# Expert tiles loaded through transposing DMAs, activation copies on VectorE

## The chip, the cores and the metric

The kernel runs on 1 core of one Trainium2 chip. The metric is the time of one execution on the device in microseconds (us). Time before: 687.04 us, the median of 3 runs (685.41 to 687.38).

## The reference, cut to what matters

The program is one transformer block on 8 sequences of 512 tokens with 256 features: a linear attention with a decaying scan, then a mixture of experts. The change lies in the second half:

```python
x = L0_attn_x
x = x + attention(layernorm(x))
xf = layernorm(x)                                   # 4096 tokens x 256
logits = xf @ router_w.T + router_b                 # 32 experts
top_vals, top_idx = top_k(logits, 4)
rw = softmax(top_vals) * 1.8                        # the shares
g = silu(xf @ gate_w[e].T); u = xf @ up_w[e].T      # 192 wide
routed = sum over the 4 chosen e of rw * ((g * u) @ down_w[e].T)
shared = (silu(xf @ shared_gate_w.T) * (xf @ shared_up_w.T)) @ shared_down_w.T
out = x + routed + shared
```

## The kernel before, in words

**First half (to about 250 us).** For each of the 8 sequences the kernel does the attention and the routing, and TensorE transposes the weights of the experts beside it. Every normalized token is written to DRAM as one row of 544 half-precision words (`xrow`): 256 high halves, 256 low halves of the same numbers, and a tail of 32 words with the token's number, its 4 shares and its 4 experts. The high and low halves make up for half precision: each product is taken as high x high + high x low + low x high.

**Listing.** POOL writes each row to the lists of its 4 experts (`xlist`) with indirect DMAs, 128 in all (`list_rows`, L589). The last 49 are issued beside the shared tiles, with a pace set by `x_turned`, the count of tiles whose x has been transposed (L585). SP fetches the rows for them (`load_list`, L441).

**Tiles.** After that one loop runs over 191 tiles of 128 rows: first 32 tiles of the shared expert (`NT`), in the order of the tokens, then 159 tiles of the experts' lists, whose place and expert are read from tables at run time. The loop is written out by hand for each engine; each function below is called for one value of t after the other, and inside it the order of the lines is the engine's order of work:

- SP (`load_tile`, L398): waits until the buffer of tile t-7 is free, then fetches 128 rows into one of `XG` = 7 buffers, six tiles ahead (L405 shared, 128 KB; L413 routed, 136 KB with the tail). The first 7 are fetched in the last step of the first half, ahead of the store of `x1` (L461). On the same queue stand the list fetches, the late experts' weights (`load_late`, L396), and the stores of the shared outputs (L506).
- TensorE (`pe_tile`, L1210): gate/up products of tile t, 6 matmuls of 384 columns (L1221); x transposes of tile t+1, 4 of 128 columns (`turn_in`, L1192); activation transposes of tile t-1, 3 of 128 columns (L1243); down projection of tile t-2, 5 matmuls of 256 columns (L1252).
- VectorE (`dve_tile`, L1058): copies the transposed x of tile t+1 from PSUM to SBUF (`turn_out`, L1045); multiplies gate and up of tile t (L1067); picks token number and share of tile t+1 from the rows' tail (`share_pick`, L1053, L1054); makes the low half of the activation (L1086, L1087). In the shared tiles it also makes low halves of the late weights (L1095).
- ACT (`act_tile`, L659): silu (L666); copies the transposed activation of tile t-1 from PSUM to SBUF (L670); makes its high half for tile t (L673); scales the output of tile t-2 by the share into one of `ROUND` = 4 buffers (L682; L684 for shared tiles), once the store or scatter of four tiles earlier has landed.
- POOL (L636 to L642): once listing is over, one accumulating indirect DMA per routed tile, which adds 128 output rows of 1 KB to the tokens' rows in DRAM. There are `ACCS` = 3 accumulators in turn, and a scatter waits for the landing of the one three tiles back (L640).

**End.** From about 640 us on the three accumulators are loaded, summed by VectorE and stored (L515, L1103, L1105, L518).

Of the kernel before, what the change touches and what calls it, by code (L numbers as in the profile page):

```python
# [5 lines left out]
def moe_block(nc, x, w_qkv, w_out, decay_param, router_w, router_b, gate_w, up_w, down_w,  # L6
# [37 lines left out]
    ID_AT, SHARE_AT, EXP_AT = 2 * H, 2 * H + 8, 2 * H + 16  # L44
# [5 lines left out]
    with ctx:  # L50
# [17 lines left out]
        xlist_e = xlist.rearrange("(e c) w -> e c w", c=CAP)  # L68
        pad_block = nc.dram_tensor("pad_scratch", [P, ROW // 2], f32, kind="Internal").ap()
# [70 lines left out]
        xg = [words.bitcast(f16) for words in xg_words]  # L140
        xT = [carve(H).bitcast(f16).rearrange("p (s c t) -> p s c t", s=2, c=HC) for _ in range(2)]
# [40 lines left out]
        shares = payload[:, :, SHARE_AT // 2 - H:SHARE_AT // 2 - H + K]  # L182
        row_experts = payload[:, :, EXP_AT // 2 - H:EXP_AT // 2 - H + K]
# [17 lines left out]
        psX = [psT[0][:, 0:H].bitcast(f16), psT[1][:, 0:H].bitcast(f16)]  # L201
# [66 lines left out]
        xg_loaded = [sem(f"xg_loaded{c}") for c in range(XG)]  # L268
        y_kept = [sem(f"y_kept{c}") for c in range(ROUND)]
        y_stored = [sem(f"y_stored{c}") for c in range(ROUND)]  # L270
        x_turned, xT_done, share_picked, token_copied = sem("x_turned"), sem("xT_done"), sem("share_picked"), sem("token_copied")
# [17 lines left out]
        def a_tile(t):  # L289
            return 0 <= t < TILES  # L290
# [80 lines left out]

        IN_LAST_PASS = STAGES * PARTS
# [9 lines left out]
        def _(sp):  # L382
# [15 lines left out]
            def load_tile(t):  # L398
                c = t % XG
                if t >= XG:  # L400
                    sp.wait_ge(x_turned, t - XG + 1)
                    if routed_tile(t - XG):
                        sp.wait_ge(share_picked, t - XG - NT + 1)
                if shared_tile(t):
                    sp.dma_start(xg_words[c][:, 0:H], xrow_tiles[t][:, 0:H]).then_inc(xg_loaded[c], 16)  # L405
                else:
# [6 lines left out]
                    sp.dma_start(xg_words[c], xlist[bass.ds(row_of[t], P)]).then_inc(xg_loaded[c], 16)  # L413
# [17 lines left out]
            FIRST = XG  # L431
# [11 lines left out]
            def step(st):  # L443
# [7 lines left out]
                if b == NB:  # L451
# [5 lines left out]
                    for t in range(FIRST):  # L457
                        load_tile(t)
# [26 lines left out]
                if st.after:  # L485
                    sp.wait_ge(prep_transposed, 9 * b + 9)
                    load_expert(sp, b + 1, 2)
                if b == 0:
# [39 lines left out]
        def _(pool):  # L528
# [29 lines left out]
            nc.gpsimd.iota(pad_row[:, ID_AT // 2:ID_AT // 2 + 1].bitcast(i32), [[0, 1]], base=T, channel_multiplier=1).then_inc(pads_made, 1)  # L558
# [21 lines left out]
            def list_rows(a, z, paced=False):  # L580

                for n in range(a, z):
                    j = n // K
                    if paced:
                        pool.wait_ge(x_turned, (n - a) // 2 + 2)  # L585
# [60 lines left out]
        def _(act):  # L646
# [12 lines left out]
            def act_tile(t):  # L659
# [7 lines left out]
                if a_tile(t - 1):  # L667
                    u = (t - 1) % 2
                    act.wait_ge(a_turned, t)
# [765 lines left out]
```

## Time and profile before

| what | value |
|---|---|
| median of 3 runs | 687.04 us (685.41 to 687.38) |
| the profiled execution, its own time | 686.94 us |
| its span, first to last instruction | 684.9 us |
| granted TensorE clock, mean over the span | 0.954 of full speed |
| busy in the span: TensorE, its weight loads, VectorE, ACT, POOL | 87%, 61%, 70%, 68%, 64% |
| DMA moved, mean | 140.41 MB, 205 GB/s |

How to read it: times in the rows are microseconds from the start of the span. PE is TensorE's matmuls, PEld its weight loads, which overlap them; DVE is VectorE, SPq the DMA queue that SyncE issues. Matmuls are pipelined and overlap, so a busy TensorE is not TensorE at its peak. The chain that ended last is followed back from the last instruction: at each step to what released it, or to the instruction before it on its engine. "idle <- releaser" tells how long an engine stood still before an instruction and what ended that; "issue" is time in which it waited for nothing that the profile shows.

### The profile page before, as it was taken

What the parts mean: (1) busy time and instruction counts of PE and PEld (TensorE: products, weight loads), DVE (VectorE), ACT (ScalarE), POOL (GpSimd) and SP (SyncE); (2) the same over time, 40 slices, a digit from 0 to 9 for tenths busy, and PEclk for the clock granted to TensorE, in tenths of its full rate; (3) what the DMA queues carried; (4) which work ended last, traced back from release to release, by engine and by line L of the source; (5) the groups of instructions that cost most, each with busy time, mean ns of one, the idle gap of its engine ahead of it and who ended that gap; (6) DMA issues with size and microseconds to landing.
All of it is one profiled execution on the core that took longest, in us unless ns stands there. A gap on an engine that the chain in (4) does not pass through costs nothing.

```text
span 684.9 us, 15755 instructions
## 1 busy us (share of the span) xinstructions
PE 597.1 (87%) x4797; PEld 416.6 (61%) x4797; DVE 478.4 (70%) x1894; ACT 462.6 (68%) x1118; POOL 438.2 (64%) x367
## 2 busy tenths in 40 slices
PE   3999998999999889995999999999999999999000
PEld 2476674665765647773777777777777777776000
DVE  2377996999989798773666666666666666666163
ACT  2667757776775447993788887888778888888000
POOL 3022267877778657773478887878888878888200
PEclk9999999999999999997999999999999999999555
DMA  9945778887784778994588887888788889886799
GB/s 289 340 130 169 212 235 252 286 269 236 251 268 157 260 258 269 340 333 144 129 144 132 145 151 138 142 143 145 143 144 136 147 140 144 142 142 84 214 411 386
DMA packets 122419, 140.41 MB, mean 205 GB/s; under 512 B 23586, under 2 KB 111170, under 8 KB 121794
## 3 DMA queue, kind: packets, MB, share of 16 engines
q1 hardware_dynamic: 89776, 97.29, 46.7%
q0 software_dynamic: 29040, 38.68, 31.8%
q10 hardware_dynamic: 3522, 3.44, 1.7%
q8 instruction: 40, 0.66, 0.4%
q14 instruction: 41, 0.34, 0.2%
HBM read 79.19 MB, written 64.89 MB: 210 GB/s over the span
## 4 chain that ended last, share of the span: by engine, by line
PE 65%; DVE 14%; DMA 5%; issue 4%; ACT 4%; POOL 3%; SPq 3%; POOLq 0%; ACTq 0%; DVEq 0%
PE psD L1252 14%; PE psK L1221 13%; PE psQ L1221 13%; PE psT L1192 6%; PE psK L1270 3%; SPq L515 3%; POOL xlist_scratch L589 2%; PE psT L1243 2%; PE psV L1243 2%; DMA W<-acc_scratch 2%; PE psQ L1270 2%; DVE W L882 2%; DMA acc_scratch<-arena 2%; PE psD L1314 2%; PE psV L1270 2%
## 5 line engine op out<-in xcount | busy, mean ns | idle before, releaser
L641 POOL DMA_INDIRECT acc_scratch<-arena x159 | 249.5, 1569 | 74.8 <-issue 41.6
L589 POOL DMA_INDIRECT xlist_scratch<-list_row,dest x128 | 134.0, 1047 | 41.6 <-issue 33.4
L1252 PE MATMUL psD<-W,arena 128*128 (+1 forms) x955 | 136.6, 274 | 0.0
L1045 DVE COPY arena<-psT 128x512 f16<-128x512 f16 x191 | 81.1, 425 | 70.7 <-PE psT L1192 70.7
L1221 PE MATMUL psK<-W,arena 128*128 (+1 forms) x576 | 110.3, 328 | 0.5 <-DVE arena L1045 0.5
L1221 PE MATMUL psQ<-W,arena 128*128 (+1 forms) x570 | 108.6, 327 | 0.1
L1252 PEld LDWEIGHTS psD<-W,arena 128*128 128x128 f16 x955 | 85.9, 98 | 7.1 <-ACT arena L670 0.3
L1192 PE MATMUL psT<-ident,arena 128*128 128x128 f16 x764 | 74.4, 220 | 6.1 <-DMA arena<-xlist_scratch 6.1
L1192 PEld LDWEIGHTS psT<-ident,arena 128*128 128x128 f16 x764 | 57.8, 98 | 33.6 <-DMA arena<-xlist_scratch 6.5
L673 ACT ACTIVATE arena<-arena 128x192 f16<-128x192 f32 x191 | 69.2, 362 | 12.4 <-DVE arena L1067 0.6
L682 ACT ACTIVATE arena<-psD,arena 128x256 f32<-128x256 f32 x159 | 72.8, 458 | 0.6 <-DMA acc_scratch<-arena 0.6
L1221 PEld LDWEIGHTS psK<-W,arena 128*128 128x128 f16 x576 | 50.8, 98 | 34.2 <-DVE arena L1045 1.1
L1086 DVE TENSOR_TENSOR arena<-arena 128x64 f16<-128x64 f32 x191 | 43.2, 226 | 40.4 <-ACT arena L673 39.6
L1221 PEld LDWEIGHTS psQ<-W,arena 128*128 128x128 f16 x570 | 50.4, 98 | 32.8 <-issue 0.5
L1087 DVE TENSOR_TENSOR arena<-arena 128x128 f16<-128x128 f32 x191 | 54.3, 285 | 0.0
L670 ACT ACTIVATE arena<-psT 128x384 f16<-128x384 f16 x95 | 46.7, 491 | 8.9 <-PE psT L1243 3.7
L670 ACT ACTIVATE arena<-psV 128x384 f16<-128x384 f16 x96 | 47.1, 491 | 7.1 <-PE psV L1243 1.9
L567 POOL TENSOR_TENSOR W<-W 128x512 f32<-128x512 f32 x16 | 20.4, 1274 | 44.3 <-DVE W L882 44.1
L666 ACT ACTIVATE arena<-psK 128x192 f32<-128x192 f32 x96 | 31.8, 331 | 23.7 <-PE psK L1221 23.7
L666 ACT ACTIVATE arena<-psQ 128x192 f32<-128x192 f32 x95 | 31.4, 330 | 20.3 <-PE psQ L1221 20.2
L728 ACT ACTIVATE W<-psT 128x384 f16<-128x384 f32 (+1 forms) x72 | 32.8, 534 | 12.7 <-PE psT L1152 12.7
L722 ACT ACTIVATE W<-psT 128x384 f16<-128x384 f32 (+1 forms) x72 | 32.6, 529 | 12.6 <-PE psT L1136 12.6
(174 smaller groups left out, 1086.7 us busy)
## 6 DMA issues: line engine op xcount, KB each, us to landing
arena<-xlist_scratch SPq DMA_DIRECT2D x159, 136.0 KB
W<-acc_scratch SPq DMA_DIRECT2D x24, 512.0 KB, 12.6
acc_scratch<-arena SPq DMA_DIRECT2D x16, 512.0 KB, 4.8
arena<-in_L_attn_x_dram SPq DMA_DIRECT2D x10, 512.0 KB, 5.6
arena<-in_L_ffn_down_w_dram SPq DMA_DIRECT2D x23, 192.0 KB, 3.1
xlist_scratch<-pad_scratch SPq DMA_DIRECT2D x32, 136.0 KB
list_row<-xrow_scratch SPq DMA_DIRECT2D x32, 136.0 KB
acc_scratch<-arena SPq DMA_DIRECT2D x33, 128.0 KB, 6.4
```

Source lines behind the costliest of these rows:

```text
L589: nc.gpsimd.indirect_dma_start(xlist[:, :], bass.IndirectOffsetOnAxis(ap=dest[:, n:n + 1], axis=0), list_row[j % LISTS][:, :], None).then_ ...
L641: nc.gpsimd.indirect_dma_start(acc[t % ACCS][:, :], bass.IndirectOffsetOnAxis(ap=token[:, (t - NT) % DEEP:(t - NT) % DEEP + 1], axis=0), y ...
L666: nc.scalar.activation(gate, psG[t % 2][:, 0:I], ACT.Silu, scale=1 / WS).then_inc(silu_done, 1)
L670: nc.scalar.activation(aT[u].rearrange("p n t -> p (n t)"), psA[u], ACT.Copy).then_inc(aT_done, 1)
L673: nc.scalar.activation(halves[t % 2][:, 0:I], act32[t % 2], ACT.Copy).then_inc(a_hi_done, 1)
L682: nc.scalar.activation(y_sb[(t - 2) % ROUND], psY[t % 2], ACT.Copy, scale=share[:, (t - 2 - NT) % DEEP:(t - 2 - NT) % DEEP + 1]).then_inc( ...
L1045: nc.vector.tensor_copy(xT[t % 2].rearrange("p s c t -> p (s c t)"), psX[t % 2]).then_inc(xT_done, 1)
L1087: nc.vector.tensor_tensor(both[:, 2 * P:3 * P], act32[t % 2][:, 0:P], both[:, 0:P], ALU.subtract).then_inc(a_split, 1)
L1192: last = nc.tensor.transpose(psX[t % 2][:, n * P:(n + 1) * P], xg[t % XG][:, n * P:(n + 1) * P], ident16[:, :])
L1221: last = nc.tensor.matmul(psG[t % 2][:, 0:GU], xT[t % 2][:, sx, h], weights(t, (2 * h + sw) * GU, GU), start=(n == 0), stop=(n == 3 * HC - 1))
L1252: last = nc.tensor.matmul(psY[u], aT[u][0:height, part], weights(t - 2, GUW + q * H, H, height), start=(n == 0), stop=(n == len(parts) - 1))
L1270: last = nc.tensor.matmul(dst[:, :], wqkv_sb[:, h, which * H + c * P:which * H + (c + 1) * P], xnT[:, h, :], start=(h == 0), stop=(h == HC ...
```

## The change

Rows arrive transposed: for each tile one `dma_start_transpose` writes the 512 half-precision words of 128 rows as four blocks of 128 x 128 into the tile's buffer, from which TensorE takes them directly. The four transposes on TensorE, their PSUM banks, and VectorE's copy fall away. A routed tile's tail (32 words a row, 8 KB) comes with a second, plain DMA into the rest of the buffer, with a semaphore of its own. Inside the tail, offsets are counted from its own start.

VectorE instead of ACT copies the transposed activation (`aT_out`), behind the product of gate and up; the share pick moves to the end of VectorE's tile. What waited for `x_turned` waits for `gu_ready`, the count of finished gate/up products: SP before it refills a buffer, POOL for the pace of its listing. Of the first 7 tile fetches 3 stay ahead of the store of `x1`, and 4 move to the end of that step. Three waits are added: TensorE for `a_done` before a gate/up product and for `y_done` before a down projection, ACT for `a_turned` before it writes the high half.

```diff
@@ -41,7 +41,7 @@
-    ID_AT, SHARE_AT, EXP_AT = 2 * H, 2 * H + 8, 2 * H + 16
+    ID_AT, SHARE_AT, EXP_AT = 0, 8, 16
@@ -66,6 +66,7 @@
+xlist16, xrow16 = xlist.bitcast(f16), xrow.bitcast(f16).rearrange("(j p) w -> j p w", p=P)
@@ -137,8 +138,8 @@
-xg = [words.bitcast(f16) for words in xg_words]
-xT = [carve(H).bitcast(f16).rearrange("p (s c t) -> p s c t", s=2, c=HC) for _ in range(2)]
+xT = [words[:, 0:H].bitcast(f16).rearrange("p (n t) -> p n t", t=P) for words in xg_words]
+tail = [words[:, H:ROW // 2] for words in xg_words]
@@ -179,8 +180,8 @@
-shares = payload[:, :, SHARE_AT // 2 - H:SHARE_AT // 2 - H + K]
-row_experts = payload[:, :, EXP_AT // 2 - H:EXP_AT // 2 - H + K]
+shares = payload[:, :, SHARE_AT // 2:SHARE_AT // 2 + K]
+row_experts = payload[:, :, EXP_AT // 2:EXP_AT // 2 + K]
@@ -198,7 +199,6 @@
-psX = [psT[0][:, 0:H].bitcast(f16), psT[1][:, 0:H].bitcast(f16)]
@@ -265,10 +265,11 @@
-xg_loaded = [sem(f"xg_loaded{c}") for c in range(XG)]
+xT_loaded = [sem(f"xT_loaded{c}") for c in range(XG)]
+tail_loaded = [sem(f"tail_loaded{c}") for c in range(XG)]
...
-x_turned, xT_done, share_picked, token_copied = sem("x_turned"), sem("xT_done"), sem("share_picked"), sem("token_copied")
+share_picked, token_copied = sem("share_picked"), sem("token_copied")
@@ -369,6 +370,10 @@
+def tails_in(t):
...
+    return 16 * len(range(t, NT - 1, -XG))
...
 def late_part(t):
@@ -398,11 +403,11 @@
     def load_tile(t):
...
-            sp.wait_ge(x_turned, t - XG + 1)
+            sp.wait_ge(gu_ready, t - XG + 1)
...
         if shared_tile(t):
-            sp.dma_start(xg_words[c][:, 0:H], xrow_tiles[t][:, 0:H]).then_inc(xg_loaded[c], 16)
+            sp.dma_start_transpose(xT[c], xrow16[t][:, 0:2 * H]).then_inc(xT_loaded[c], 16)
         else:
@@ -410,7 +415,8 @@
-            sp.dma_start(xg_words[c], xlist[bass.ds(row_of[t], P)]).then_inc(xg_loaded[c], 16)
+            sp.dma_start_transpose(xT[c], xlist16[bass.ds(row_of[t], P), 0:2 * H]).then_inc(xT_loaded[c], 16)
+            sp.dma_start(tail[c], xlist[bass.ds(row_of[t], P), H:ROW // 2]).then_inc(tail_loaded[c], 16)
@@ -428,7 +434,7 @@
-    FIRST = XG
+    FIRST, AT_ONCE = XG, 3
     def load_list(j):
@@ -454,7 +460,7 @@
-            for t in range(FIRST):
+            for t in range(AT_ONCE):
@@ -485,6 +491,9 @@
+        if b == NB:
+            for t in range(AT_ONCE, FIRST):
+                load_tile(t)
@@ -555,7 +564,7 @@
-    nc.gpsimd.iota(pad_row[:, ID_AT // 2:ID_AT // 2 + 1].bitcast(i32), [[0, 1]], base=T, channel_multiplier=1).then_inc(pads_made, 1)
+    nc.gpsimd.iota(pad_row[:, H + ID_AT // 2:H + ID_AT // 2 + 1].bitcast(i32), [[0, 1]], base=T, channel_multiplier=1).then_inc(pads_made, 1)
     def k_sum_product(b):
@@ -582,7 +591,7 @@
-                pool.wait_ge(x_turned, (n - a) // 2 + 2)
+                pool.wait_ge(gu_ready, (n - a) // 2 + 1)
@@ -664,12 +673,10 @@
-        if a_tile(t - 1):
-            u = (t - 1) % 2
-            act.wait_ge(a_turned, t)
-            nc.scalar.activation(aT[u].rearrange("p n t -> p (n t)"), psA[u], ACT.Copy).then_inc(aT_done, 1)
...
+            if t >= 2:
+                act.wait_ge(a_turned, t - 1)
@@ -1040,33 +1047,33 @@
-    def turn_out(t):
-        dve.wait_ge(x_turned, t + 1)
-        nc.vector.tensor_copy(xT[t % 2].rearrange("p s c t -> p (s c t)"), psX[t % 2]).then_inc(xT_done, 1)
+    def aT_out(t):
...
+        dve.wait_ge(a_turned, t + 1)
+        nc.vector.tensor_copy(aT[t % 2].rearrange("p n t -> p (n t)"), psA[t % 2]).then_inc(aT_done, 1)
...
     def share_pick(t):
...
-            came = xg[t % XG]
-            nc.vector.tensor_copy(token[:, n:n + 1], came[:, ID_AT:ID_AT + 2].bitcast(i32)).then_inc(token_copied, 1)
-            nc.vector.scalar_tensor_tensor(matched[:, n * K:(n + 1) * K], came[:, EXP_AT:EXP_AT + 2 * K].bitcast(f32), owner_all[:, t - NT:t - NT + 1],
-                                           came[:, SHARE_AT:SHARE_AT + 2 * K].bitcast(f32), ALU.is_equal, ALU.mult,
+            came = tail[t % XG]
+            dve.wait_ge(tail_loaded[t % XG], tails_in(t))
+            nc.vector.tensor_copy(token[:, n:n + 1], came[:, ID_AT // 2:ID_AT // 2 + 1].bitcast(i32)).then_inc(token_copied, 1)
+            nc.vector.scalar_tensor_tensor(matched[:, n * K:(n + 1) * K], came[:, EXP_AT // 2:EXP_AT // 2 + K], owner_all[:, t - NT:t - NT + 1],
+                                           came[:, SHARE_AT // 2:SHARE_AT // 2 + K], ALU.is_equal, ALU.mult,
...
     def dve_tile(t):
         if t == 0:
...
-            turn_out(0)
...
-        if a_tile(t + 1):
-            turn_out(t + 1)
...
-        if a_tile(t + 1):
-            share_pick(t + 1)
+        if a_tile(t - 1):
+            aT_out(t - 1)
         if t == 0:
@@ -1085,6 +1092,8 @@
+        if a_tile(t + 1):
+            share_pick(t + 1)
@@ -1185,13 +1194,6 @@
-    def turn_in(t):
...
-        pe.wait_ge(xg_loaded[t % XG], 16 * (t // XG + 1))
-        for n in range(2 * HC):
-            last = nc.tensor.transpose(psX[t % 2][:, n * P:(n + 1) * P], xg[t % XG][:, n * P:(n + 1) * P], ident16[:, :])
-        last.then_inc(x_turned, 1)
@@ -1209,16 +1211,17 @@
     def pe_tile(t):
         if t == 0:
-            turn_in(0)
...
-            pe.wait_ge(xT_done, t + 1)
+            pe.wait_ge(xT_loaded[t % XG], 16 * (t // XG + 1))
+            if t >= 2:
+                pe.wait_ge(a_done, t - 1)
...
-                    last = nc.tensor.matmul(psG[t % 2][:, 0:GU], xT[t % 2][:, sx, h], weights(t, (2 * h + sw) * GU, GU),
+                    last = nc.tensor.matmul(psG[t % 2][:, 0:GU], xT[t % XG][:, sx * HC + h], weights(t, (2 * h + sw) * GU, GU),
@@ -1227,8 +1230,6 @@
-        if a_tile(t + 1):
-            turn_in(t + 1)
         if t == 0:
@@ -1247,6 +1248,8 @@
+            if t >= 4:
+                pe.wait_ge(y_done, t - 3)
```

## Rows read from the trace of the kernel before

**Rows 1.** The page, part 4: chain that ended last, by engine, by line.

```profile
PE 65%; DVE 14%; DMA 5%; issue 4%; ACT 4%; POOL 3%; SPq 3%; POOLq 0%; ACTq 0%; DVEq 0%
PE psD L1252 14%; PE psK L1221 13%; PE psQ L1221 13%; PE psT L1192 6%; PE psK L1270 3%; SPq L515 3%; POOL xlist_scratch L589 2%; PE psT L1243 2%; PE psV L1243 2%; DMA W<-acc_scratch 2%; PE psQ L1270 2%; DVE W L882 2%; DMA acc_scratch<-arena 2%; PE psD L1314 2%; PE psV L1270 2%
```

**Rows 2.** Windows: length, busy us and count by engine, clock, DMA share, GB/s.

```profile
310.00:320.00 10.00, 3.89 (x38) 2.62 (x36) 2.05 (x6) 1.29 (x4) 3.90 (x4) 0.90 0.30 98
...
500.00:550.00 50.00, 50.00 (x468) 35.93 (x466) 34.23 (x182) 40.25 (x104) 40.46 (x27) 1.00 0.83 143
...
640.00:685.00 45.00, 0.00 (x0) 0.00 (x0) 19.59 (x16) 0.00 (x0) 0.00 (x0) 0.50 0.96 375
```

**Rows 3.** The chain in order of time, one routed tile: start, us, what.

```profile
451.83 0.22 PE psT L1192 x4
452.05 0.17 PE psV L1243 x3
452.22 0.55 PE psD L1252 x5
452.76 0.98 PE psK L1221 x6
```

**Rows 4.** Timeline of POOL's scatters, first and last: start, us, engine, line.

```profile
333.36 1.62 POOL L641 DMA_INDIRECT acc_scratch<-arena  x1 [18.44 <-ACT arena L682]
...
635.80 1.56 POOL L641 DMA_INDIRECT acc_scratch<-arena  x1 [0.31 <-issue]
637.66 1.56 POOL L641 DMA_INDIRECT acc_scratch<-arena  x1 [0.30 <-issue]
```

**Rows 5.** Waits of POOL: us in total, times, longest us.

```profile
POOL acc_scratch L641 <- DMA acc_scratch<-arena: 6.4, 15, 0.8
```

**Rows 6.** Timeline, from the first paced listing to the routed tiles' ramp.

```profile
250.56 1.15 PE L1221 MATMUL psK<-W,arena 128*128 128x384 f16 x6 [0.47 <-DVE arena L1045]
...
252.22 0.99 POOL L589 DMA_INDIRECT xlist_scratch<-list_row,dest  x1 [5.48 <-PE psT L1192]
...
301.13 0.45 SPq L441 DMA_DIRECT2D list_row<-xrow_scratch  x1
...
313.96 0.96 POOL L589 DMA_INDIRECT xlist_scratch<-list_row,dest  x1 [0.30 <-issue]
...
317.70 0.36 SPq L413 DMA_DIRECT2D arena<-xlist_scratch  x1
...
319.95 0.61 PE L1192 MATMUL psT<-ident,arena 128*128 128x128 f16 x4 [6.11 <-DMA arena<-xlist_scratch]
...
325.52 0.63 PE L1192 MATMUL psT<-ident,arena 128*128 128x128 f16 x4
```

**Rows 7.** Timeline of one routed tile from its products to its split.

```profile
502.63 1.14 PE L1221 MATMUL psK<-W,arena 128*128 x6
...
504.12 0.42 DVE L1045 COPY arena<-psT 128x512 f16<-128x512 f16 x1 [0.46 <-PE psT L1192]
...
504.46 0.35 DVE L1067 SCALAR_TENSOR_TENSOR arena<-psK,arena 128x192 f32<-128x192 f32 x1
...
505.38 0.29 DVE L1087 TENSOR_TENSOR arena<-arena 128x128 f16<-128x128 f32 x1
```

**Rows 8.** DMA queues and issues from 450 to 600 us: packets, MB, share; counts.

```profile
q0 software_dynamic: 11140, 10.14, 55.5%
q1 hardware_dynamic: 11232, 10.87, 27.7%
...
arena<-xlist_scratch SPq DMA_DIRECT2D x78, 136.0 KB
acc_scratch<-arena POOLq DMA_INDIRECT x79
```

**Rows 9.** SP's DMA issues of two lines: ns min/median/max, first and last start.

```profile
L413 SPq DMA_DIRECT2D arena<-xlist_scratch x159: 332/333/362, 317.7 to 616.5; - x159
...
L396 SPq DMA_DIRECT2D arena<-in_w_late_dram x27: 333/455/1330, 230.3 to 297.1; - x27
```

## Prediction, before the changed kernel ran

> **What bounds the kernel now.** I read the chain that ended last first: TensorE carries 65% of it, and its largest lines are the expert tiles' down projection (L1252) and gate/up products (L1221), with the x transposes (L1192) next at 6% [rows 1]. Then the windows, because the kernel has stages with different limits. From 320 to 634 us the routed tiles run; a stretch in their middle shows TensorE busy all 50 of 50 us at the full clock, POOL 40.46, ACT 40.25, VectorE 34.23 [rows 2]. Before it lies a hole: between 310 and 320 us TensorE works 3.89 us. After it, from 640 us on, TensorE does nothing and the DMA engines add up and store the result at 375 GB/s [rows 2]; the change doesn't touch that.
>
> One routed tile on the chain is 0.22 us of x transposes, 0.17 of activation transposes, 0.55 of down projection and 0.98 of gate/up: 1.92 us, back to back [rows 3]. The x transposes are therefore on the path, and without them TensorE needs 1.70 us.
>
> But POOL is just behind. Its accumulating scatter takes 1.56 us, and each next one starts 1.86 us after the last even where nothing holds it, as the last two show (635.80 and 637.66); the first starts at 333.36 [rows 4]. From first to last are 304.3 us for 158 steps, 1.926 each, so POOL has 0.06 us of slack per tile. The wait table says the same: in 15 of 159 scatters POOL was released by the landing of an earlier scatter, 6.4 us in all [rows 5]. What bounds the routed stage after the change is POOL, unless the new DMAs are worse.
>
> The hole before it has another cause. The rows are listed by 49 more indirect DMAs, the first at 252.22 and the last at 313.96, 1.29 us apart, and only then can SP fetch the first routed tile (317.70), which reaches TensorE at 319.95 after 6.11 us of idleness [rows 6]. Faster shared tiles only lengthen that hole.
>
> **The change, part by part.**
> *TensorE loses 4 transposes per tile* (191 tiles). In the 159 routed ones 0.22 us leaves the path; POOL's 1.86 lets only 1.926 - 1.863 = 0.063 of it through, times 158 = **-9.9 us**. The other 0.16 us turns into waiting: ACT and TensorE late, POOL never idle. In the 32 shared tiles the gain is hidden by the listing: nothing.
>
> *VectorE loses the x copy and gains the activation copy; ACT loses it.* The chain for one tile is now gate/up from 502.63 to 503.77, x copy from 504.12 to 504.54, gating from 504.46, split done at 505.67 [rows 7]: 1.90 us after the products end, and the x copy holds back the gating by about 0.3. Without it 1.6 to 1.7 us remain, against 1.70 us of TensorE work that covers it. The new copy (384 columns where the x copy had 512, so 0.32 to 0.42 us) falls while ACT makes the high half. Costed at nothing; if this cover is short, TensorE waits up to 0.1 us per tile, still under POOL's 1.86.
>
> *New waits.* VectorE waits for the tail's landing before it picks a share; queued behind it is the next tile's gating, and TensorE and ACT wait for that. TensorE waits for the gating two tiles back and the scaled output four back, ACT for the activation turn before it overwrites a half. All of these are older than what the engine has just finished, and the tail is fetched six tiles ahead: nothing. SP frees a buffer at the end of the products instead of the x transpose, up to 1.7 us later in a lead of six tiles: nothing, if loads land as now.
>
> *Start of the listing.* It waits for the first gate/up instead of the second x transpose. That product now starts at 250.56, and the first paced listing is 0.5 us after its end [rows 6]; freed of the turn and its copy it starts some 0.4 to 0.7 us earlier. Gain 0.3 to 1.2, I take **-0.9**, if the listing's inputs keep up: the last one is issued by SP at 301.13 [rows 6], 12.8 us ahead of the last listing.
>
> *Ramp after the hole.* TensorE comes back slow: four transposes take 0.61 and 0.63 us there [rows 6]. Three tiles enter before the first scatter, and the last two of their turns lie on the ramp: gain 0 to 3, I take **-1.5**. Against it, the first shared store queued behind the fetch on SP waits for a longer issue and one more DMA: **+0.5**, bounds 0.3 to 1.7. ACT, and the tiles behind it, wait for that store.
>
> *DMA engines.* Over 150 us of routed tiles the scatter queue holds 55.5% and the load queue 27.7% of 16 engines [rows 8]. Per tile that is 0.555 x 150 x 16 / 79 = 16.9 us and 0.277 x 150 x 16 / 78 = 8.5 us of engine time, together 25.4; POOL's pace offers 16 x 1.863 = 29.8. There is room for 4.4. No row shows a transposing DMA. From below, by bytes: 8.0 for its 128 KB and 0.5 for the 8 KB tail. From above, by packets at 8.5 us / 144 = 59 ns: 7.6 for the tail's 128 rows, 30 if the transpose splits rows into four blocks of 128 columns. I take 9 and 2.5, nearer the bytes because the rows read are the same 1 KB: 16.9 + 11.5 = 28.4, which fits closely.
>
> *SP.* Per routed tile it now issues one DMA in 0.33 us; among its other loads the longest issue was 1.33 [rows 9]. The second DMA costs 0.33, and 0.1 I allow for registers and waits, so 1.863 - 0.33 - 0.1 = 1.43 us is left for the transposing issue; between 0.33 and 1.33 it stays hidden, I take 0.5. Moved past each other: before the x1 store only 3 tile loads remain, and 4 now stand ahead of the late weights and a list fetch, 4 x 0.33 to 4 x 1.33 us. What ACT loses to late weights lies in the shared tiles, whose cover is the hole.
>
> The sum: -9.9 - 0.9 - 1.5 + 0.5 = -11.8. The profiled execution took 686.94 us (684.9 of span, 2.0 around it), 0.1 under the median of 687.04. So 675.1, I say **675**. The bounds of the three small terms put it between 673.1 and 678.4; with 2 us for the spread of the three runs, 671 to 680.
>
> **Rivals.**
> *A, slower: the DMA engines become the bound.* Place: the 16 engines in the routed stage. It decides once transpose and tail together take more than 12.9 us of engine time (8.5 + 4.4). For: shares of 55.5 and 27.7% [rows 8] and a new stream of small rows. Against: bytes hardly grow. With the tail at a packet's price and the transpose at its bytes, 16.9 + 7.6 + 8.0 = 32.5, 2.03 us per tile, +0.105 x 158 = +17, and with the 1.9 us of the start **702**. With both at packet price 3.4 us per tile, beyond 900.
>
> *B, nothing: the landing of the scatter takes the wait's place.* POOL waits for the scatter three tiles back, and in 15 cases that already released it [rows 5]. If busier engines stretch that landing by some 0.2 us, the 0.06 us per tile is eaten and only the 1.9 us at the start remain: **685**, just inside or outside what a measurement here tells from no change, 0.3% or 2.1 us. For: the fastest pace is no faster than what POOL shows now. Against: only a tenth of the scatters were held.
>
> *C, slower: transposing DMAs go one at a time.* Now a load's 2.24 us from issue (317.70) to TensorE (319.95) [rows 6] is hidden since six are in flight. If the crossbar, or SP's issue, takes them one after the other, a tile costs at least those 2.24 us: +0.314 x 158 = +50, less the start's 1.9 **735**. Against: loads of this size are issued in 0.33 us [rows 9] without waiting for a landing.
> The Trainium skill speaks for C: "VectorE: DVE Perf Modes", section "The three transpose paths", gives 390 ns for a 128x128 transpose on TensorE and 1309 ns through the DMA crossbar. On TensorE the trace differs: 0.22 us for four, 55 ns each [rows 3]. If a tile's four blocks took the page's 1309 ns each with nothing overlapped, an estimate of 5.2 us per tile would give about 1200 us; no row here shows it.
>
> **How the numbers follow.** Forecast 0.53, A 0.22, B 0.13, C 0.12. The forecast is faster; B is no change; A and C are slower: 0.53, 0.13, 0.34. A stands that high because 28.4 of 29.8 is tight; C is low as nothing in the rows suggests it. The range runs from 670 (the lower bounds and the spread, rounded) to 712, which holds B and A at its price with some room; C and A's far end are left out. The likeliest case alone has 671 to 680.
>
> **What would show it.** Right: L1192 and its copy gone, scatters 1.86 us apart from first to last with "issue" before them, TensorE busy below 95% in the routed stage, its idle time ended by ACT, first scatter near 331. A: DMA share above 0.95 there and TensorE released by the transposing loads. B: scatters still 1.92 apart, released by the DMA of earlier ones. C: SP's transposing DMA lasting over 1.4 us, or loads landing 2 us or more apart. The prediction is wrong if TensorE waits for x in the routed stage at all, or if scatters are over 1.9 us apart.

## The result, and the profile after

The changed kernel takes **746.29 us** (median of 9 runs, 743.35 to 749.37) against 686.97 (10 runs, 685.41 to 687.88) beside it: ratio 1.086, 95% interval 1.084 to 1.088. It is slower by 59 us; the forecast of 675 and its range up to 712 are both missed. The profiled execution took 750.69 us, 4.4 more than the median, with a span of 748.8 against 684.9 before; what follows is read from it.

The page's chain that ended last, by engine and by line, against [rows 1]:

```profile
SPq 34%; PE 17%; DMA 16%; DVE 14%; issue 10%; ACT 5%; POOL 3%; ACTq 0%; POOLq 0%; DVEq 0%
SPq L418 20%; SPq L419 8%; DMA acc_scratch<-arena 6%; DMA arena<-xlist_scratch 6%; PE psK L1273 3%; SPq L524 2%; PE psQ L1224 2%; DMA W<-acc_scratch 2%; PE psQ L1273 2%; PE psD L1317 1%; DVE W L889 1%; POOL xlist_scratch L598 1%; PE psK L1224 1%; DVE stats L817 1%; PE psD L1255 1%
```

TensorE fell from 65% to 17%. In its place stands SP's queue, with two lines of its own: L418 issues the transposing DMA of a routed tile and L419 its tail. (L410 is the transposing DMA of a shared tile.) Their issue records, nanoseconds min/median/max and first and last start, against [rows 9]:

```profile
L418 SPq DMA_TRANSPOSE arena<-xlist_scratch x159: 1188/1196/2797, 327.9 to 690.2; - x159
L419 SPq DMA_DIRECT2D arena<-xlist_scratch x159: 342/422/1509, 329.3 to 691.6; - x159
L410 SPq DMA_TRANSPOSE arena<-xrow_scratch x32: 1194/1242/2319, 233.4 to 315.4; - x32
```

One plain fetch cost SP 0.333 us; now a tile costs 1.196 + 0.422. The timeline of SP in the middle of the stage shows what that makes of its cycle:

```profile
501.64 1.19 SPq L418 DMA_TRANSPOSE arena<-xlist_scratch  x1
503.03 0.42 SPq L419 DMA_DIRECT2D arena<-xlist_scratch  x1
503.65 1.24 SPq L418 DMA_TRANSPOSE arena<-xlist_scratch  x1
...
507.81 2.71 SPq L418 DMA_TRANSPOSE arena<-xlist_scratch  x1
...
512.73 0.42 SPq L419 DMA_DIRECT2D arena<-xlist_scratch  x1
514.14 1.21 SPq L418 DMA_TRANSPOSE arena<-xlist_scratch  x1
```

From 501.64 to 503.65 are 2.01 us: 1.19 + 0.42 and 0.40 of register work and gaps. That is the floor. Every eighth tile SP also reads the next row numbers (512.73 to 514.14 is 1.41, where 0.62 is usual), and now and then one issue lasts 2.7 us. From the first L418 to the last are 362.3 us for 158 steps, **2.29 us each**, of which the mean issue is 1.27 and the mean tail 0.47. Nothing but its own work holds SP there. Its wait table has these lines from 330 to 690 us, 3.0 us in all (L393 reads the row numbers); before the change it waited 186.2 us in 147 tiles for a free buffer (that line is in the section on why the prediction was wrong):

```profile
SPq L393 <- PE psK L1224: 1.8, 3, 0.8
SPq L393 <- PE psQ L1224: 0.9, 2, 0.5
SPq L418 <- PE psQ L1224: 0.3, 1, 0.3
```

POOL's scatters follow, against 333.36 and 637.66 in [rows 4]:

```profile
354.21 1.62 POOL L650 DMA_INDIRECT acc_scratch<-arena  x1 [29.03 <-ACT arena L689]
...
700.57 1.56 POOL L650 DMA_INDIRECT acc_scratch<-arena  x1 [0.30 <-issue]
```

So the 63.9 us between the two spans lie in two places: the first scatter comes **20.85 us** later, and first to last takes 346.36 us in place of 304.30, **42.06 us** more (2.19 against 1.926 per tile). The scatters are a little closer than the loads because the loads' lead is used up: 26.3 us from the first load to the first scatter, 10.4 from the last to the last. The end adds 1.0.

Who waits for SP in the routed stage is in the wait table (us in total, times, longest us):

```profile
DVE arena L1063 <- DMA arena<-xlist_scratch: 42.0, 48, 2.5
...
PEld psQ L1224 <- DMA arena<-xlist_scratch: 36.0, 36, 3.8
PEld psK L1224 <- DMA arena<-xlist_scratch: 33.9, 36, 2.7
```

TensorE waits for x in 72 tiles, and VectorE waits for the tail before it can pick a token. In the windows of the stage TensorE falls from 50.00 busy us to 41.29 [rows 2], with a DMA share of 0.96:

```profile
320.00:330.00 10.00, 4.66 (x36) 2.78 (x33) 2.44 (x9) 1.70 (x5) 3.90 (x4) 0.88 0.22 70
500.00:550.00 50.00, 41.29 (x309) 25.87 (x306) 27.89 (x151) 23.36 (x66) 33.73 (x22) 0.97 0.96 120
```

The first of these lines shows that the hole has moved by ten microseconds. The last list fetch and listing, and the first routed load, against 301.13, 313.96 and 317.70 [rows 6], from the timelines of SP and POOL:

```profile
315.44 1.22 SPq L410 DMA_TRANSPOSE arena<-xrow_scratch  x1
316.77 0.52 SPq L447 DMA_DIRECT2D list_row<-xrow_scratch  x1
317.33 0.43 SPq L515 DMA_DIRECT2D acc_scratch<-arena  x1
...
327.90 1.21 SPq L418 DMA_TRANSPOSE arena<-xlist_scratch  x1
```

```profile
324.22 0.96 POOL L598 DMA_INDIRECT xlist_scratch<-list_row,dest  x1 [0.30 <-issue]
```

In the shared tiles the list fetches, the stores (L515) and the late weights stand in the same queue behind the 1.2 us issues, and the listing ends ten microseconds later.

The DMA engines look full too. Queues and issues from 450 to 600 us, against [rows 8]:

```profile
q0 software_dynamic: 9725, 8.85, 55.9%
q1 hardware_dynamic: 45405, 9.20, 41.6%
...
arena<-xlist_scratch SPq DMA_TRANSPOSE x67
```

A tile's loads now take 0.416 x 150 x 16 / 67 = 14.9 us of engine time, where 8.5 were taken before. Two theories are therefore open. **S**: SP's issue time sets the pace. **D**: the engines do, or the landing of the loads.

### The profile page after: what moved, and what is told of

Same layout as the page of the kernel before. It is cut to its first block, busy times and chain, and to the rows that moved or that the text cites. A ratio compares the mean times of both kernels' runs of the same rounds, so it can differ in the third digit from the quotient of the medians.

```text
span 748.8 us, 14920 instructions
## 1 busy us (share of the span) xinstructions
PE 581.4 (78%) x4033; PEld 372.1 (50%) x4033; DVE 470.2 (63%) x1894; ACT 373.0 (50%) x927; POOL 437.6 (58%) x367
## 4 chain that ended last, share of the span: by engine, by line
SPq 34%; PE 17%; DMA 16%; DVE 14%; issue 10%; ACT 5%; POOL 3%; ACTq 0%; POOLq 0%; DVEq 0%
SPq L418 20%; SPq L419 8%; DMA acc_scratch<-arena 6%; DMA arena<-xlist_scratch 6%; PE psK L1273 3%; SPq L524 2%; PE psQ L1224 2%; DMA W<-acc_scratch 2%; PE psQ L1273 2%; PE psD L1317 1%; DVE W L889 1%; POOL xlist_scratch L598 1%; PE psK L1224 1%; DVE stats L817 1%; PE psD L1255 1%
## 5 line engine op out<-in xcount | busy, mean ns | idle before, releaser
L1224 PE MATMUL psK<-W,arena 128*128 (+1 forms) x576 | 112.8, 333 | 24.0 <-DMA arena<-xlist_scratch 23.7
L1224 PEld LDWEIGHTS psK<-W,arena 128*128 128x128 f16 x576 | 54.2, 100 | 62.4 <-DMA arena<-xlist_scratch 33.9
L1224 PEld LDWEIGHTS psQ<-W,arena 128*128 128x128 f16 x570 | 52.8, 98 | 63.0 <-DMA arena<-xlist_scratch 36.0
L1074 DVE SCALAR_TENSOR_TENSOR arena<-psK,arena 128x192 f32<-128x192 f32 x96 | 34.3, 357 | 62.8 <-ACT arena L675 61.0
L1074 DVE SCALAR_TENSOR_TENSOR arena<-psQ,arena 128x192 f32<-128x192 f32 x95 | 34.0, 357 | 58.2 <-ACT arena L675 57.5
L1063 DVE COPY arena<-arena 128x1 int32<-128x1 int32 x159 | 23.8, 149 | 44.0 <-DMA arena<-xlist_scratch 42.0
L1244 PE MATMUL psV<-ident,arena 128*128 128x128 f16 x288 | 32.9, 224 | 22.4 <-DVE arena L1094 22.2
L1244 PE MATMUL psT<-ident,arena 128*128 128x128 f16 x285 | 32.3, 223 | 17.4 <-DVE arena L1094 17.0
L1244 PEld LDWEIGHTS psV<-ident,arena 128*128 128x128 f16 x288 | 20.0, 99 | 46.6 <-DVE arena L1094 41.2
L1244 PEld LDWEIGHTS psT<-ident,arena 128*128 128x128 f16 x285 | 19.1, 98 | 41.8 <-DVE arena L1094 32.9
```

The source lines that it names most:

```text
L1074: nc.vector.scalar_tensor_tensor(act32[t % 2], psG[t % 2][:, I:GU], 1 / WS, gate, ALU.mult, ALU.mult).then_inc(a_done, 1)
L1224: last = nc.tensor.matmul(psG[t % 2][:, 0:GU], xT[t % XG][:, sx * HC + h], weights(t, (2 * h + sw) * GU, GU), start=(n == 0), stop=(n == 3 ...
L1244: last = nc.tensor.transpose(psA[u][:, n * P:(n + 1) * P], halves[u][:, n * P:(n + 1) * P], ident16[:, :])
```

## The experiments

**Tails issued by ACT.** After the first eight, a routed tile's tail goes out on ACT's queue, and SP's wait for the share pick goes with it.

```diff
 sp.dma_start_transpose(xT[c], xlist16[bass.ds(row_of[t], P), 0:2 * H]).then_inc(xT_loaded[c], 16)
-sp.dma_start(tail[c], xlist[bass.ds(row_of[t], P), H:ROW // 2]).then_inc(tail_loaded[c], 16)
+if t < NT + BATCH:
+    sp.dma_start(tail[c], xlist[bass.ds(row_of[t], P), H:ROW // 2]).then_inc(tail_loaded[c], 16)
...
+act.wait_ge(share_picked, t - XG - NT + 1)
+act.dma_start(tail[t % XG], xlist[bass.ds(tail_row_of[t], P), H:ROW // 2]).then_inc(tail_loaded[t % XG], 16)
```

> The tail's DMA of all but the first 8 routed tiles is issued from ACT's queue instead of SP's; the DMA engines move the same bytes in the same packets. Theory S (SP's issue sets the pace: 1.19 us for the transposing DMA, 0.42 for the tail, some 0.4 of gaps, 2.0 and more per tile): SP needs about 1.5 us per tile, the scatters come 1.87 to 1.95 us apart, and the time falls by some 50 to 60 us to 687 to 697. Theory D (the 16 DMA engines, 0.97 busy in the routed stage, set the pace): the same bytes, so 740 to 750 as before the edit.

Measured 712.66 us (709.11 to 715.28), ratio 1.037 (1.033 to 1.041). Scatters run from 352.77 to 659.50, 1.941 apart in place of 2.19, with the same DMAs in flight and the DMA share from 500 to 550 us at 1.14 in place of 0.96: SP's queue it is. With the tails gone SP waits for a free buffer again, 63.7 us in 100 waits from 360 to 650 us, so it is no longer what holds most tiles. The time expected was missed because the start hardly moved (352.77 against 354.21).

**Plain loads in place of transposing ones.** Same bytes; TensorE multiplies with untransposed words.

```diff
-sp.dma_start_transpose(xT[c], xrow16[t][:, 0:2 * H])
+sp.dma_start(xg_words[c][:, 0:H], xrow_tiles[t][:, 0:H])
-sp.dma_start_transpose(xT[c], xlist16[bass.ds(row_of[t], P), 0:2 * H])
+sp.dma_start(xg_words[c][:, 0:H], xlist[bass.ds(row_of[t], P), 0:H])
```

> Both transposing DMAs are replaced by plain DMAs of the same 128 KB into the same buffer, so the rows arrive untransposed and the products are of the wrong matrix; the tail's DMA stays on SP. Everything else of the change stays. S and D both: SP needs about 1.2 us per tile and the engines are relieved, so what remains is the rest of the change as the prediction had it: scatters 1.86 to 1.88 apart, 675 to 680 us. A third theory R (something else of the change, the copy moved to VectorE or the new waits, costs the time): above 700.

Measured 689.39 us (687.20 to 691.79), ratio 1.003 (1.000 to 1.005). The whole loss is gone with the transposing DMAs, but the forecast gain does not come: scatters start at 333.29 and run 1.940 apart, not 1.863. In its wait table ACT waits for scatters to land before it may overwrite one of four output buffers, 61 times where it was once before, and POOL waits for ACT:

```profile
ACT arena L689 <- DMA acc_scratch<-arena: 46.6, 61, 2.3
...
POOL acc_scratch L650 <- ACT arena L689: 17.3, 24, 1.9
```

**Half the columns.** Only the 256 high halves are transposed; products with low halves use them again.

```diff
-sp.dma_start_transpose(xT[c], xlist16[bass.ds(row_of[t], P), 0:2 * H])
+sp.dma_start_transpose(xT[c][:, 0:HC], xlist16[bass.ds(row_of[t], P), 0:H])
```

> The transposing DMAs take only the 256 high halves of a row, half the blocks; the low halves of x are left out (the high ones stand in for them in the products). S with a price per block: SP's issue falls from 1.19 to about 0.6, scatters at about 1.9, time 690 to 705. S with a fixed price per DMA: the issue stays near 1.2, the time within 1.5% of 746. D: the engines' share of these loads falls by half, and the time goes to 690 to 700 with the issue still at 1.2.

Measured 741.29 us (one run). The load queue's share halves to 20.8%, the DMA share of the window falls to 0.74, and yet tiles come 2.14 apart. The issue does not shrink with the work, as S with a fixed price per DMA expected, and SP still waits only 2.9 us from 330 to 682:

```profile
L418 SPq DMA_TRANSPOSE arena<-xlist_scratch x159: 1167/1174/2300, 326.6 to 680.6; - x159
```

**No scatter.** POOL stores 1 KB with a plain DMA instead of adding 128 rows.

```diff
-nc.gpsimd.indirect_dma_start(acc[t % ACCS][:, :], ..., y_sb[t % ROUND], None, compute_op=ALU.add).then_inc(y_stored[t % ROUND], 16)
+pool.dma_start(acc[t % ACCS][T:T + 16, 0:16], y_sb[t % ROUND][0:16, 0:16]).then_inc(y_stored[t % ROUND], 16)
```

> POOL's accumulating scatter of each routed tile is replaced by a 1 KB plain DMA to the unused rows behind the accumulator: the routed sum is left out, and over half of the engines' busy time in the routed stage goes. S: the transposing issue stays at 1.19 and the tiles at 2.0 to 2.3 us, time 715 to 745. D: the tiles fall to TensorE's 1.7 to 1.8 us, time below 690.

Measured 738.44 us (one run). With the DMA engines at a share of 0.36 between 500 and 550 us the transposing DMAs still go out (682.7 - 328.2) / 158 = 2.24 us apart. They land 2.7 us after issue in the median, far inside a lead of six tiles:

```profile
L418 SPq DMA_TRANSPOSE arena<-xlist_scratch x159: 1188/1194/2348, 328.2 to 682.7; - x159
```

```profile
q1 hardware_dynamic: 46096, 9.34, 33.1%
...
arena<-xlist_scratch SPq DMA_TRANSPOSE x68, 2.7
```

SP's issue is as long as with busy engines, and it waits 1.4 us in all from 330 to 682. D falls as the cause of the 2.19: neither full engines nor landings are needed for it. They are worth the difference of SP's step from 2.29, 0.05 us per tile.

**One plain load per tile.** As with plain loads, but rows and tail come in one DMA, as before the change.

```diff
-sp.dma_start_transpose(xT[c], xlist16[bass.ds(row_of[t], P), 0:2 * H]).then_inc(xT_loaded[c], 16)
+sp.dma_start(xg_words[c], xlist[bass.ds(row_of[t], P)]).then_inc(xT_loaded[c], 16)
-sp.dma_start(tail[c], xlist[bass.ds(row_of[t], P), H:ROW // 2]).then_inc(tail_loaded[c], 16)
...
-dve.wait_ge(tail_loaded[t % XG], tails_in(t))
+dve.wait_ge(xT_loaded[t % XG], 16 * (t // XG + 1))
```

> Each tile comes with one plain DMA of whole rows, as before the change (136 KB, tail included); TensorE takes the untransposed words as if they were turned, so the output is another one. What is left of the change is TensorE without x transposes, the activation copy on VectorE and the new waits. Theory P (the prediction's: POOL's issue is the bound once TensorE is relieved): scatters 1.863 to 1.88 us apart, about 677 us. Rival T (the tail's second DMA is what stretches the scatters' landing in the plain variant with two DMAs): this one 1.87, that one 1.94. Rival B (the landing of the scatters takes the wait's place whatever the loads are): 1.93 to 1.95 apart as in the plain variant, 687 to 690 us, ACT waiting 40 us or more for landings before it writes an output buffer.

Measured 686.64 us (684.06 to 687.39), ratio 0.998 (0.996 to 1.000): no change that can be told. Scatters are 1.920 apart, from 331.10. This is the change as the forecast priced it, TensorE relieved and loads costing no more than they did, and it is worth 1.3 us (by the interval 0 to 3), not 12. The second DMA (rival T) accounts for 0.02 us per tile. What holds the tiles:

```profile
ACT arena L688 <- DMA acc_scratch<-arena: 44.8, 76, 1.7
...
POOL acc_scratch L649 <- issue: 36.1, 118, 0.4
POOL acc_scratch L649 <- ACT arena L688: 13.4, 24, 1.3
...
POOL acc_scratch L649 <- DMA acc_scratch<-arena: 3.9, 9, 1.3
```

POOL runs at its 1.863 most of the time (0.31 us before 118 of the scatters) and 24 times stands 0.56 us on average until ACT releases it; in 19 of these ACT's output had itself just waited for a landing. The excess is (1.920 - 1.863) x 158 = 9.0 us, nearly all of the 9.9 that were to be gained.

**Six output buffers.** The same with the space of the dropped x buffers given to ACT's outputs.

```diff
-ROUND = 4
+ROUND = 6
```

> As the kernel with one plain load, with six output buffers for ACT in place of four. If the landings hold the tiles through ACT's output buffers: scatters 1.87 to 1.89 us apart, 677 to 680 us, ACT's wait for landings below 10 us. If they hold POOL itself through its three accumulators, or if the DMA engines are the bound: no change against four buffers, with POOL's own wait for landings grown in place of ACT's.

Measured 682.06 us (681.44 to 683.70), ratio 0.992 (0.989 to 0.995); scatters 331.77 to 631.79, 1.899 apart. About 4.6 us come back, so some of the landings did hold the tiles through the buffers. ACT's wait stays at 39.6 us where under 10 were expected. A likely reason, not tested, is that with TensorE faster than POOL, ACT fills any number of buffers and then waits, so that most of that row costs nothing by itself. The remaining 0.036 us per tile (5.7 us) lie mostly in seven holes of POOL, 0.6 to 1.7 us long, six of them behind ACT; what makes them was not settled.

**Shared stores on ACT too.** Added to the kernel with tails on ACT.

```diff
-sp.wait_ge(y_done, t - 2)
-sp.dma_start(acc1_tiles[t - 3], y_sb[(t - 3) % ROUND]).then_inc(y_kept[(t - 3) % ROUND], 16)
...
+act.wait_ge(y_done, t - 2)
+act.dma_start(acc1_tiles[t - 3], y_sb[(t - 3) % ROUND]).then_inc(y_kept[(t - 3) % ROUND], 16)
```

> The changed kernel with the routed tails issued by ACT, and now the shared tiles' output stores too. Theory S (SP's issue time is the bound, in the shared tiles as well: 1.2 us of transposing load, 0.5 of store, 0.45 of late weights and 0.5 of list fetch per tile delay the listing): 0.5 us leave SP per shared tile, so the last listing comes 8 to 12 us earlier (about 313 to 316 us) and the first scatter at 335 to 341 in place of 352.8; with scatters still 1.94 apart some 695 to 702 us. Rival L (the late start comes from slow landings of transposing loads or from POOL's listing itself): first scatter still near 352, about 712 us.

Measured 706.02 us (703.79 to 709.10), ratio 1.028 (1.024 to 1.031). The first scatter moves to 340.47, in S's range, but not by S's way: the last listing moves only to 322.90, so most of those 12 us were the ramp's, where each fetch had shared SP with a store. Scatters are now 1.98 apart, and the time misses its range.

**Six output buffers there.**

> As the one before (tails and shared stores on ACT), with six output buffers in place of four. If landings held through ACT's output buffers cost the routed stage its 1.94 us per tile: 1.88 to 1.91 apart, 5 to 9 us less than with four buffers, near the kernel before the change (684 to 694). If the DMA engines, whose queue shares sum to 1.13 with transposing loads and tails, are the bound there: still 1.93 to 1.95 apart, no gain over 2 us.

Measured 705.26 us (699.42 to 707.53), ratio 1.026 (1.022 to 1.030), 0.8 us less and within the spread; scatters from 338.24 to 649.23, 1.968 apart, above both expected spacings. Deeper buffers don't help here, which points to the engines: with SP relieved, D comes second.

**Only the shared tiles plain.** The changed kernel, L410 alone as a plain DMA.

```diff
-sp.dma_start_transpose(xT[c], xrow16[t][:, 0:2 * H]).then_inc(xT_loaded[c], 16)
+sp.dma_start(xg_words[c][:, 0:H], xrow_tiles[t][:, 0:H]).then_inc(xT_loaded[c], 16)
```

> The changed kernel with only the 32 shared tiles fetched by plain DMAs of the same bytes (untransposed, so their output is another one); the routed tiles stay as changed. Theory S (SP's queue, filled by 1.2 us per transposing load, holds back the list fetches and so the listing): last listing back at 311 to 316 us, first routed load at 315 to 319, first scatter at 334 to 341 in place of 354.2; scatters still 2.19 apart, so 726 to 733 us. Rival L (the late start is the routed ramp's own, from the transposing loads there): first scatter still after 348, 740 us or more.

Measured 736.88 us (one run), scatters 2.17 apart. The last listing is back at 314.27 and the first routed load at 318.0, both as before the change, but the first scatter comes at 343.88: outside both expectations. From 250 to 326 us POOL's listing waits 8.1 us for gate/up products and 9.5 without a releaser that the profile names, against 12.2 and 18.2 in the changed kernel. By this run 10.3 of the 20.85 us belong to the shared tiles' issues and 10.5 to the ramp. There nine leftover shared stores stand between routed loads, and each load, tail and store takes 2.4 us of SP, where a load and a store took 1.0 before. ACT waits for these stores, and the first scatter comes 2.7 to 2.8 us after the last one's issue: 351.47 and 354.21 in the changed kernel, 341.08 and 343.88 here, 330.59 and 333.36 before. Both parts are SP's queue.

**Half the columns, with SP relieved and six buffers.** The edit of the half columns on top of the kernel before last.

> As the kernel with tails and shared stores on ACT and six output buffers, but with only the 256 columns of high halves transposed per tile. SP's issue stays (1.17 us in place of 1.19), the DMA engines' work for loads is halved. Theory D2 (what is left above the plain kernel with one load, 1.97 against 1.90 us per tile, is the DMA engines' contention between transposing loads and scatters): 1.89 to 1.92 apart, 6 to 12 us less than 705. Rival S2 (what is left is SP's 1.2 us and its irregular fetches): 1.94 to 1.97 apart, no gain over 3 us.

Measured 685.09 us (680.77 to 686.98), ratio 0.995 (0.992 to 0.998), with scatters from 333.19 to 636.31, 1.918 apart. SP's issue stays near 1.2 (1.177 us), the work of the engines for loads is halved, and 20 us go. Of the 0.069 us per tile that were left above the plain kernel with six buffers (1.968 against 1.899), 0.050 go with the halved traffic, so most of it is D2: the transposing traffic against the scatters. D2's price of 6 to 12 us was too low. Between the two profiled executions the gain is 14.1 us, 7.9 in the routed stage and 5.1 before its first scatter. Its queues from 450 to 600 us, and those of the kernel with all columns:

```profile
q0 software_dynamic: 11378, 10.36, 65.2%
q1 hardware_dynamic: 23007, 5.24, 18.6%
q10 hardware_dynamic: 11376, 0.65, 5.4%
```

```profile
q0 software_dynamic: 11075, 10.09, 61.7%
q1 hardware_dynamic: 41379, 9.98, 39.8%
q10 hardware_dynamic: 10962, 0.63, 11.9%
```

With all columns the shares sum to 1.13 (records of one engine overlap), with half to 0.89.

**Half the rows.** The changed kernel with 64 rows per transposing DMA after the first seven tiles.

```diff
-sp.dma_start_transpose(xT[c], xlist16[bass.ds(row_of[t], P), 0:2 * H])
+sp.dma_start_transpose(xT[c][:, :, 0:P // 2], xlist16[bass.ds(row_of[t], P // 2), 0:2 * H])
```

> The changed kernel with transposing DMAs of 64 rows in place of 128 after the first seven tiles (the other half of a buffer keeps old rows). If SP's price belongs to the instruction: issue 1.15 to 1.2 us, scatters 2.1 to 2.2 apart, 738 to 747 us. If it goes by rows: issue near 0.75 us, a tile's cycle on SP near 1.6 us, scatters 1.93 to 1.96 apart, 690 to 705 us.

Measured 742.59 us (one run), scatters 2.15 apart, both in the first range. Down to half of a tile's rows or columns, the price belongs to the instruction:

```profile
L418 SPq DMA_TRANSPOSE arena<-xlist_scratch x159: 1169/1177/2388, 328.0 to 683.1; - x159
```

**Two shared tiles in one DMA.** The changed kernel with 256 rows per transposing DMA in the shared tiles.

```diff
-sp.dma_start_transpose(xT[c], xrow16[t][:, 0:2 * H]).then_inc(xT_loaded[c], 16)
+if t % 2:
+    sp.dma_start_transpose(xT_two[c // 2], xrow16[t // 2][:, 0:2 * H]).then_inc(xT_loaded[c - 1], 16)
```

> The changed kernel with one transposing DMA of 256 rows for every two shared tiles (16 of them in place of 32, eight tile buffers in place of seven); the routed tiles stay as changed. If SP's price belongs to the instruction: 1.2 us each, 0.6 per shared tile; last listing at 313 to 318 us, first scatter at 342 to 346 in place of 354.2, as with plain loads there, scatters still 2.19 apart, 733 to 739 us. If it goes by rows from 128 on: issue near 2.4 us, first scatter at 352 to 356, 744 to 749 us.

Measured 742.84 us (741.05 to 743.73), ratio 1.080 (1.074 to 1.087); the first scatter at 347.57. Neither expectation holds: 256 rows cost neither 1.2 nor 2.4 us, but 1.3 at the least and 1.76 in the median, 0.88 a tile:

```profile
L413 SPq DMA_TRANSPOSE arena<-xrow_scratch x16: 1302/1762/3450, 232.5 to 304.0; - x16
```

None of the runs that compute the whole block beats the kernel before. The best that left work out (one plain load, six buffers) gained 0.8%, so not much was there to be had from transposing elsewhere. A version that transposes only high halves by DMA and low halves on TensorE was not tried.

## Why the prediction was wrong

**The step that failed is the SP term:** "between 0.33 and 1.33 it stays hidden, I take 0.5". The issue is 1.196 us, inside that bound; what failed is the sum it was put into, a budget of 1.43 after a second DMA at 0.33 and 0.1 "for registers and waits". Measured are 0.42 (mean 0.47) for the second DMA and 0.40 for registers and gaps at the floor, 0.55 on average with the row numbers: 1.27 + 0.47 + 0.55 = 2.29 in place of 0.5 + 0.33 + 0.1. The 0.1 was not read from any row, and one was there: the wait table of SP's queue before the change.

```profile
SPq L403 <- DVE arena L1054: 186.2, 147, 1.5
```

SP's slack was 186.2 / 158 = 1.18 us per tile of 1.926, so it already spent 0.75 us on a tile with one DMA of 0.33. Added are 1.196 - 0.333 for the issue and 0.42 plus 0.20 (502.83 to 503.03) for the tail, 1.48: more than the slack, and 1.926 + 0.30 = 2.2 us per tile. That forecasts 2.2 where 2.19 between scatters and 2.29 between loads were measured, about +47 us in the stage. The 1.196 itself was in no row before. But SP's 0.75 us hold one plain issue of 0.33, so with a second DMA at 0.33 any transposing issue above 1.863 - 0.75 = 1.11 us would have shown, and the forecast's own bound reached 1.33.

**Rival C** named this mechanism, "the crossbar, or SP's issue, takes them one after the other", and gave 735, at a chance of 0.12. Its place was right, its price came by accident: it used 2.24 us from issue to TensorE, a latency, where the 2.29 is SP's own time. Of its own test the first half failed (an issue of over 1.4 us; it was 1.196) and the second fits, since loads go out 2.29 us apart. The Trainium skill's page "VectorE: DVE Perf Modes", section "The three transpose paths", spoke for C with 390 and 1309 ns for one block. The runs bear out its order but not a price of 1309 ns per block: a DMA of four blocks takes 1.2 us of SP and, in the run without scatters, landed in 2.7. The Trainium skill's page "Advanced Engine Details and Errata", section "X-Bar Transpose (TRN2)", says that such DMAs are as fast as regular ones. The runs differ from it: the issue is 3.6 times as long, and the engine time per 128 KB is 0.412 x 150 x 16 / 78 = 12.7 us (tails on ACT, beside the scatters) where 8.5 carried 136 KB plain.

**The -9.9 us** failed too, and something close to rival B happens: with loads at their old cost the time stays (686.64; B gave 685), and the two more output buffers, which gave 4.6 us back, show that about half of the loss is the scatters' landing. The way is another: B had POOL waiting for the scatter three tiles back, and that row has only 3.9 us. The sentence against it, "only a tenth of the scatters were held", looked at POOL alone; ACT's wait for the same landings, through four buffers, came once in the stage and became 76 waits. What the other half is stays open.

**The shared tiles** at nothing, "hidden by the listing": wrong, since the listing hangs on the same SP queue, by the rows it is fed and by the products that pace it. I had looked at the four loads moved past the late weights and a list fetch, but not at the price of all 32 loads in that queue. **The ramp** at -1.5 + 0.5 became +10.5 for the same reason: the +0.5 counted "the first shared store" behind a longer fetch, and there are nine. Where loads were plain, the three small terms held in their sum: in the kernel with one plain load the first scatter came at 331.10, where the forecast said "near 331". One by one they are not shown; the last listing moved by 1.8 us there (312.15), outside its bounds of 0.3 to 1.2, and by 0.6 the other way with six buffers (314.57).

**DMA engines.** I took 9 + 2.5 = 11.5 us of engine time per tile; 14.9 were measured beside the scatters and 0.331 x 150 x 16 / 68 = 11.7 without them, so what the sum left out is that the two streams stretch each other. Rival A's mechanism is real and comes second: it forecast 2.03 us per tile, and with SP relieved 1.97 is measured, 1.92 with half the columns. In the changed kernel itself it costs little: SP's step is 2.24 us with half the columns and without scatters, against 2.29. A's own signs were met all the same, a DMA share of 0.96 and TensorE released by the transposing loads; late loads look alike whether the engines or the issuing queue makes them late.

**Right:** VectorE's activation copy takes 0.348 us (forecast 0.32 to 0.42), and with plain loads the swap with ACT costs nothing visible; the added waits for `a_done`, `a_turned` and `y_done` appear in no large row. The wait for the tail was costed at nothing because "the tail is fetched six tiles ahead"; with SP behind, that lead was gone: 42.0 us.

## What to carry to other kernels

A queue that issues DMAs is an engine with a time per tile. Read its slack from its own waits, add every instruction that comes with a new DMA (registers, second transfer), and look who else is queued there. Tell a late issue from a slow transfer by the queue's own waits: here they fell from 186.2 us to 3.0. A transposing DMA cost about the same with half its rows or columns, and one of 256 rows less than two of 128 (1.76 us against 2 x 1.24), so few large pieces take less of the queue. Whether they pay on a queue with no other work was not tried; beside a TensorE that transposes a tile in 0.22 us no run here gained by them. When a bound is removed with another 3% behind it, look at every engine that waits for that second bound's results before counting on the 3%.

## What the runs showed of the hardware that was not expected

- Issuing a transposing DMA holds SP 1.17 to 1.20 us in the median of the routed stage, with 128 rows of 512 or of 256 half-precision words, or 64 rows of 512; a plain one of 128 x 512 words 0.33. It stays 1.19 when the DMA share falls to 0.36. With 256 rows it is 1.30 at the least and 1.76 in the median. The longest single issue of the routed stage was 2.3 to 3.0 us in each of these runs; why was not settled.
- One transposing DMA of 128 KB makes 41853 / 78 = 537 packets (tails on ACT), where the plain 136 KB made 11232 / 78 = 144 before the change.
- ACT issued the 8 KB tail in 0.339 us (median), SP in 0.422.
